# Softmax division moved to the context, rotated halves added on GpSimd, another order within a pair of heads

### What does this kernel compute?

```python
qkv = jnp.einsum('bsh,hf->bsf', x, wqkv).reshape(b, s, 3, H, D)
q, k, v = (qkv[:, :, 0], qkv[:, :, 1], qkv[:, :, 2])
...
q = rope_alternate(q, pos)      # first * cos - second * sin, second * cos + first * sin
k = rope_alternate(k, pos)
q = q / jnp.sqrt(jnp.float32(D)).astype(q.dtype)
logits = jnp.einsum('bqhd,bkhd->bhqk', q, k)
...
probs = jax.nn.softmax(logits + causal, axis=-1)
ctx = jnp.einsum('bhqk,bkhd->bqhd', probs, v).reshape(b, s, H * D)
return jnp.einsum('bsf,fh->bsh', ctx, wo)
```

### What does the change do?

The probabilities stay unscaled. At the end of a step GpSimd spreads the inverse sums of a pair into a tile of 128 x 512 (64 equal columns for each head and row group). TensorE transposes the four blocks of that tile in a new place `r` of the step after next, ScalarE copies the result into the tile of the context, and VectorE multiplies the context by it on its way out of PSUM. The addition of the rotated parts goes from VectorE to GpSimd. Two of the five banks of transposed probabilities, which VectorE copied, are copied by ScalarE; the copy of the context by ScalarE is gone. Transposes now wait for the last exponentials of their pair, and the places of a step have another order.

```diff
+            inv_wide = sb("r_inv_wide", [P, 2, N])
...
             TBANK = [[(0, 0)], [(1, 0)], [(0, 1), (0, 3)], [(1, 1), (1, 3)], [(0, 2), (1, 2)]]
-            T_ON_ACT = [True, False, True, False, False]
+            T_ON_ACT = [True, True, True, False, True]
+            SHARE = len(TBANK)
...
-            STEP = ["x", "s0", "f0", "q0", "s1", "t0", "t1", "q1", "v", "t2", "f1", "q2", "s2", "t3", "t4"]
+            STEP = ["x", "s0", "t0", "q0", "r", "f0", "s1", "t1", "t2", "q1", "f1", "v", "s2", "q2", "t3", "t4"]
             COS_LAG, SIN_LAG, ADD_LAG = 1, 2, 3
 
+            PKEYS = [(g - 1, int(place[1:])) if place[0] == "t" else (g - 2, SHARE) for g in range(B * HP + 2)
+                     for place in STEP if place[0] == "t" and 0 < g <= B * HP or place == "r" and g >= 2]
...
-            pring = Ring(sem, "rope_probT", 2, [(p, n) for p in range(HP) for n in range(5)])
+            pring = Ring(sem, "rope_probT", 2, PKEYS)
...
+                    elif what == "r" and second:
+                        turn(*second, SHARE)
...
                     def prob_transpose(b, p, n):
-                        if n in (0, 1):
-                            pe.wait_ge(s_prob, b * H + (2 * p + n + 1))
-                        pring.wait_empty(pe, (p, n), b)
+                        key = (b * HP + p, n)
+                        if n < 2:
+                            sring.wait_freed(pe, (p, NS - 1, n), b)
+                        if n == SHARE:
+                            pe.wait_ge(s_wide, b * HP + p + 1)
+                        pring.wait_empty(pe, key, 0)
+                        if n == SHARE:
+                            for t in range(TILES):
+                                ins = nc.tensor.transpose(PB[pring.slot(key)][:, t * P:(t + 1) * P],
+                                                          inv_wide[:, p % 2, t * P:(t + 1) * P], ident[:, :])
+                            pring.fill(ins, key)
+                            return
                         at = 0
                         for e, k in TBANK[n]:
                             for t in range(k, TILES):
-                                ins = nc.tensor.transpose(PB[pring.slot((p, n))][:, at:at + P],
+                                ins = nc.tensor.transpose(PB[pring.slot(key)][:, at:at + P],
                                                           prob[:, p % 2, e, OFF[t] + k * P:OFF[t] + (k + 1) * P],
                                                           ident[:, :])
                                 at += P
-                        pring.fill(ins, (p, n))
+                        pring.fill(ins, key)
...
-                            pring.wait_freed(pe, (p, n), b)
+                            pring.wait_freed(pe, (b * HP + p, n), 0)
...
                     def keep_probT(b, p, n):
-                        if T_ON_ACT[n]:
-                            pring.wait_full(act, (p, n), b)
+                        key = (b * HP + p, n)
+                        if n == SHARE:
+                            pring.wait_full(act, key, 0)
+                            pring.free(nc.scalar.activation(ctxT[:, p, :], PB[pring.slot(key)][:, :], ACT.Copy), key)
+                        elif T_ON_ACT[n]:
+                            pring.wait_full(act, key, 0)
                             e, k = TBANK[n][0]
-                            pring.free(nc.scalar.activation(probT[:, p % 2, e, OFFT[k]:OFFT[k] + 512],
-                                                            PB[pring.slot((p, n))][:, :], ACT.Copy), (p, n))
-
-                    def keep_ctx(b, p):
-                        cring.wait_full(act, p, b)
-                        cring.free(nc.scalar.activation(ctxT[:, p, :], CB[0][:, :], ACT.Copy), p)
+                            if n < 4:
+                                ins = nc.scalar.activation(probT[:, p % 2, e, OFFT[k]:OFFT[k] + 512],
+                                                           PB[pring.slot(key)][:, :], ACT.Copy)
+                            else:
+                                ins = nc.scalar.activation(probT[:, p % 2, :, OFFT[k]:OFFT[k] + 256],
+                                                           PB[pring.slot(key)][:, :].rearrange("p (a q) -> p a q", a=2),
+                                                           ACT.Copy)
+                            pring.free(ins, key)
...
-                    def by_sin(b, u, n):
-                        k = n - SIN_LAG
-                        if not 0 <= k < NQK:
-                            return
-                        g = item(b, u, k)
-                        pool.wait_ge(s_crossed[g % C], 16 * CROSSINGS * (g // C + 1))
-                        nc.gpsimd.tensor_tensor(crossed[:, g % C, :], crossed[:, g % C, :], rope_sb[:, 1, :], ALU.mult)\
-                            .then_inc(s_sin, 1)
-
-                    def begin():
-                        for n in range(len(PROJ)):
-                            by_sin(0, 0, n)
-
-                    def step(b, p, before, final):
-                        in_turn(b, p, before, final, lambda b, p, n: None, lambda b, p: None, lambda b, p, n: None,
-                                lambda b: None, by_sin,
-                                lambda k, j: ffn_pool(pool, k, j))
-                        if p == 2 and not final:
-                            norm.pool_rstd(pool, b + 1)
-                        if p < HP:
-                            for e in range(2):
-                                alone(pool, s_inv, b * H + (2 * p + e + 1))
-                                for t in range(TILES):
-                                    row = prob[:, p % 2, e, OFF[t]:OFF[t] + (t + 1) * P]
-                                    ins = nc.gpsimd.tensor_scalar(row, row, inv[:, p % 2, e, t:t + 1], 1.0, ALU.mult, ALU.mult)
-                                ins.then_inc(s_prob, 1)
-
-                    run_steps(pool, begin, step, lambda b: None)
-                    for j in range(PHASES):
-                        ffn_pool(pool, 2 * PAIRS - 1, j)
-
-                @block.vector
-                def _(dve):
-                    def src(j):
-                        return lambda t: xs(j, t)
-
-                    def side(k, j):
-                        if k >= PAIRS and j == 0:
-                            cring.wait_freed(dve, "out", 2 * (k - PAIRS) + 1)
-                        ffn_dve(dve, k, j)
-
                     def rotate(b, u, n):
                         k = n - ADD_LAG
                         if 0 <= k < NQK:
                             g = item(b, u, k)
                             w, i = PROJ[k]
-                            dve.wait_ge(s_cos, g + 1)
-                            dve.wait_ge(s_sin, g + 1)
-                            nc.vector.tensor_tensor((qT if w == "q" else kT)[:, u * HQ + i, :], by_cos[:, g % Y, :],
+                            pool.wait_ge(s_cos, g + 1)
+                            pool.wait_ge(s_sin, g + 1)
+                            nc.gpsimd.tensor_tensor((qT if w == "q" else kT)[:, u * HQ + i, :], by_cos[:, g % Y, :],
                                                     crossed[:, g % C, :], ALU.add).then_inc(s_rot, 1)
+                        k = n - SIN_LAG
+                        if 0 <= k < NQK:
+                            g = item(b, u, k)
+                            pool.wait_ge(s_crossed[g % C], 16 * CROSSINGS * (g // C + 1))
+                            nc.gpsimd.tensor_tensor(crossed[:, g % C, :], crossed[:, g % C, :], rope_sb[:, 1, :],
+                                                    ALU.mult).then_inc(s_sin, 1)
+
+                    def begin():
+                        for n in range(len(PROJ)):
+                            rotate(0, 0, n)
+
+                    def step(b, p, before, final):
+                        in_turn(b, p, before, final, lambda b, p, n: None, lambda b, p: None, lambda b, p, n: None,
+                                lambda b: None, rotate,
+                                lambda k, j: ffn_pool(pool, k, j))
+                        if p == 2 and not final:
+                            norm.pool_rstd(pool, b + 1)
+                        if p < HP:
+                            pool.wait_ge(s_inv, b * H + 2 * p + 2)
+                            if b * HP + p >= 2:
+                                pring.wait_full(pool, (b * HP + p - 2, SHARE), 0)
+                            nc.gpsimd.tensor_scalar(inv_wide[:, p % 2, :].rearrange("p (t e d) -> p t e d", t=TILES, e=2),
+                                                    inv[:, p % 2, :, :].rearrange("p e t -> p t e").unsqueeze(3)
+                                                    .broadcast_to([P, TILES, 2, DH]), 1.0, 1.0, ALU.mult, ALU.mult)                                .then_inc(s_wide, 1)
...
+                    def share_ctx(b, p):
+                        cring.wait_full(dve, p, b)
+                        pring.wait_freed(dve, (b * HP + p, SHARE), 0)
```

(52 more changed lines are left out.)

### What does the profiler show before the change?

How to read it: one execution, slowest core, us unless ns; L and a number is a source line. 1 busy time by engine, 2 the same in 40 slices (tenths; PEclk the granted TensorE clock), 3 DMA queues, 4 the chain that set the end, 5 groups by cost and what they waited for, 6 DMA issues and landing times.

```text
span 1608.1 us, 27568 instructions
## 1 busy us (share of the span) xinstructions
PE 1369.8 (85%) x10138; PEld 1033.3 (64%) x10138; DVE 987.3 (61%) x2360; ACT 728.2 (45%) x1872; POOL 627.6 (39%) x848
## 2 busy tenths in 40 slices
PE   5998998899989976788988889888889888899853
PEld 4776868687776863565756556656556656567542
DVE  2636455363646544887786786777687777776523
ACT  3333242423324213566465555655565564655511
POOL 1212132022304203655465465464555555454310
PEclk8999999999999995899999999999999999999985
DMA  5410000000000002111121111112111211111000
GB/s 179 77 52 14 1 1 1 1 1 1 1 1 1 1 1 61 45 46 35 27 53 40 25 43 41 34 46 54 27 33 47 52 35 34 40 35 33 14 0 14
DMA packets 42550, 50.25 MB, mean 31 GB/s; under 512 B 11761, under 2 KB 23857, under 8 KB 42033
## 3 DMA queue, kind: packets, MB, share of 16 engines
q1 hardware_dynamic: 40800, 47.17, 12.0%
q10 hardware_dynamic: 1616, 1.32, 0.3%
HBM read 10.70 MB, written 4.19 MB: 9 GB/s over the span
## 4 chain that ended last, share of the span: by engine, by line
PE 26%; DVE 16%; POOL 13%; issue 3%; ACT 3%; SPq 1%; DMA 0%; POOLq 0%; DVEq 0%; PEldq 0%; ACTq 0%
POOL r_prob L1685 11%; PE bank L1571 7%; PE bank L1554 5%; DVE r_ntop L1726 4%; PE bank L1535 4%; PE bank L1592 4%; PE bank L1518 2%; DVE r_probT L1745 2%; DVE r_probT L1747 2%; PE bank L1514 2%; DVE r_by_cos L1717 2%; ACT r_prob L1628 2%; DVE rows L224 1%; POOL r_crossed L1667 1%; SPq L1793 1%
## 5 line engine op out<-in xcount | busy, mean ns | idle before, releaser
L1628 ACT ACTIVATE r_prob<-bank,r_ntop 128x512 f32<-128x512 f32 (+3 forms) x512 | 264.0, 524 | 313.4 <-DVE r_ntop L1726 313.3
L1685 POOL TENSOR_SCALAR r_prob<-r_prob,r_inv 128x128 f32<-128x128 f32 (+3 forms) x512 | 287.5, 582 | 286.4 <-DVE r_inv L1736 286.1
L1726 DVE TENSOR_REDUCE r_ntop<-bank 128x1 f32<-128x512 f32 (+3 forms) x512 | 220.9, 483 | 126.3 <-PE bank L1540 124.8
L1535 PE MATMUL bank<-r_kT,r_qT 64*128 64x256 f32 (+1 forms) x1536 | 209.6, 384 | 74.3 <-ACT r_prob L1628 73.7
L1554 PE MATMUL bank<-ident,r_prob 128*128 128x128 f32 x1280 | 195.7, 287 | 48.0 <-POOL r_prob L1685 38.5
L1535 PEld LDWEIGHTS bank<-r_kT,r_qT 64*128 64x128 f32 x1536 | 141.5, 193 | 137.4 <-issue 134.7
L1667 POOL TENSOR_TENSOR r_crossed<-r_crossed,rope_sb 128x512 f32<-128x512 f32 x128 | 175.0, 1380 | 116.6 <-DMA r_crossed<-r_straight 116.6
L1554 PEld LDWEIGHTS bank<-ident,r_prob 128*128 128x128 f32 x1280 | 138.8, 143 | 81.4 <-POOL r_prob L1685 49.8
L1236 POOL TENSOR_TENSOR prob<-prob,inv 128x392 f32<-128x392 f32 x64 | 54.4, 849 | 346.1 <-DVE inv L1311 346.1
L1571 PE MATMUL bank<-r_probT,r_vals 128*64 128x512 f32 (+3 forms) x1024 | 154.2, 444 | 0.8 <-issue 0.8
L1319 DVE COPY z<-bank 128x512 f32<-128x512 f32 x128 | 81.4, 678 | 100.3 <-PE bank L1000 100.3
(11 more groups left out here) (239 smaller groups left out, 2322.9 us busy)
## 6 DMA issues: line engine op xcount, KB each, us to landing
r_crossed<-r_straight SPq DMA_DIRECT2D x512, 64.0 KB, 2.0
out_dram<-x SPq DMA_DIRECT2D x8, 256.0 KB, 2.7
wqkv_sb<-in_L_attn_a_w_qkv_dram SPq DMA_DIRECT2D x1, 1536.0 KB, 7.9
wide<-in_L_attn_b_wqkv_dram SPq DMA_DIRECT2D x3, 512.0 KB, 3.5
unmixed<-cmat SPq DMA_DIRECT2D x8, 128.0 KB, 3.1
wide<-unmixed SPq DMA_DIRECT2D x1, 1024.0 KB, 4.7
mixed<-wide SPq DMA_DIRECT2D x1, 1024.0 KB, 4.5
cmat<-mixed SPq DMA_DIRECT2D x8, 128.0 KB, 5.8
```

The source lines that it names most:

```text
L1535: nc.tensor.matmul(dst[e][:, at + lo:at + hi], qT[rows[e], p, t * P:(t + 1) * P], kT[rows[e], p, lo:hi], start=(lo == 0), stop=False, skip ...
L1628: ins = nc.scalar.activation(prob[:, p % 2, e, OFF[t]:OFF[t] + w], SB[sring.slot((p, n, e))][:, at:at + w], ACT.Exp, bias=ntop[:, p % 2, e ...
L1685: ins = nc.gpsimd.tensor_scalar(row, row, inv[:, p % 2, e, t:t + 1], 1.0, ALU.mult, ALU.mult)
L1726: ins = nc.vector.tensor_reduce(ntop[:, p % 2, e, t:t + 1], SB[sring.slot((p, n, e))][:, at:at + w], AX_X, ALU.max, negate=True)
```

### How fast was the old version?

| What | Before |
|---|---|
| Time, median of 3 runs | 1606.57 us (1605.19 to 1607.58) |
| Profiled execution: its own time, its span | 1609.84 us, 1608.1 us |
| Busy over the span: PE, PEld, DVE, ACT, POOL | 85%, 64%, 61%, 45%, 39% |
| Busy in 700 to 1500 us: PE, DVE, ACT, POOL | 697.9, 586.2, 457.2, 431.8 us |
| Scaling of the probabilities on POOL, 512 instructions | 287.5 us, 582 ns each |
| Chain that ended last: PE, DVE, POOL, ACT | 26%, 16%, 13%, 3% |

### What was predicted before the run?

TensorE was taken as near its bound in the rotary attention, waiting on exponentials and GpSimd's scaling. Waits 79 us less, minus 38 us of added transposes, gave about 41 us gain: 1568 us, range 1545 to 1595.

### Faster or slower?

Change in run time: -3.7%.

The changed kernel took 1547.05 us (median of 4 runs, 1542.88 to 1552.73) against 1607.07 us of the kernel before beside it (1605.19 to 1610.3): a ratio of 0.9627 with a 95% interval of 0.9584 to 0.9669, 60 us less. The profiled execution took 1542.88 us, its span is 1541.1 us.

The account below looks back on a forecast made before the run.

Parts of the forecast that it names:

- 79 us of waits less: TensorE in the rotary attention: 70 us of waits go over 57 pairs, which is 79 us over 64.
- GpSimd's scaling was on the way: Ahead of the transposes, TensorE's 30.4 us wait for GpSimd to scale the probabilities (700 to 1500 us) goes nearly whole.
- The score waits: TensorE's 65.5 us of waiting for ScalarE's exponentials to free a score bank (700 to 1500 us): some 40 go.
- more PE work between the groups of scores: Transposes, a projection and feed-forward work between score groups give maxima and exponentials more time; no size of its own.
- a lighter VectorE: VectorE, in the chain ahead of the exponentials, loses additions and copies, gains a multiply: 2.5 us less of 14.0 a pair.
- ScalarE's idle time for the two copies: ScalarE takes two more copies, 1.2 us a pair, and has idle time for them.
- The price of the transposes: Four added transposes a pair on TensorE cost 0.6 us, 38 us over 64 pairs.
- GpSimd's load: GpSimd swaps 4.5 us of scaling for two additions of about 1.4 us and one spreading pass: no heavier than before.
- The spreading pass: GpSimd's one added pass a pair, spreading the inverse sums, takes 1 to 1.5 us.
- The way to the other side: GpSimd's additions delay rotated q and k, score waits stay 65 us, transposes eat the rest: about 1612 us; slower, chance 0.08.

### Why was the prediction right in its direction and range, and where its sum was off?

The prediction was 1568 us, with 1545 to 1595, from a gain of about 41 us: 79 us of waits less and 38 us of transposes more. Measured were 1547 us, 2 us inside the lower end, and a gain of 60 us (67 us between the two profiled spans). Both terms were too large: against the two profiles the waits by 8 us (79 for 70.9 us less idle) and the transposes by 34 us (38 for 3.9 us more busy). The two errors pull opposite ways, so the gain was 26 us short and not 34.

**The cause.** The main cause of the shorter time is the new order of a pair, which the moved division makes possible. The whole change with only the old order put back took 1588.9 us, a ratio to the kernel before of 0.986 where the new order has 0.9627; from first to last scores it took 877.8 us against 835.3. The division alone, in the old order and with VectorE's work as before, took 1586.5 us, a ratio of 0.9844. The order alone, with the scaling left on GpSimd, took 1695.05 us, as PE then waited 159.8 us for the scaled probabilities. Division and order together, with VectorE's additions and copies back, took 1553.64 us, a ratio of 0.9654, and have practically all of the gain.

**GpSimd's scaling was on the way: right.** The prediction took the wait ahead of the transposes for lost time that would go nearly whole. It went from 38.5 us to nothing over the span. With the division alone the waits for exponentials did not grow into its place: they fell from 73.7 to 62.7 us.

**The score waits: size right, one of the two reasons wrong.** It expected some 40 of 65.5 us to go between 700 and 1500 us, and 38.0 went. It gave two reasons, more PE work between the groups of scores and a lighter VectorE. The first carries nearly all of it. In the old order PE had 0.7 us of projection and at times a slice of the feed-forward block between the first and second scores, while a maximum (0.68 us) and an exponential (0.68 us) had to free a bank; then it had 5 us of work between the second and third. With four transposes moved ahead of the second scores, and nothing else of the new order, waits there fell from 31 to 8 and the stretch of the scores became 27.1 us shorter: 11.0 us at those waits, 9.5 us at the transposes, which no longer stand close behind one another, and a part in busy time. The waits that went were short, mostly of 0.3 us; what is left at the second scores in the changed kernel are 11, and three of them, at the layer norm of the next batch, last 5.5 us each.

The second reason failed as the change has it. VectorE's busy time is 115 us less with its additions and copies moved away, and the stretch is 2.4 us shorter for it with the new order and 4.5 us longer with the old one. But that work went to ScalarE and GpSimd, which are in the loop too: in the old order the score waits fell by 8.8 us and the waits for ScalarE's copies rose by 5.5 us. No run takes work off VectorE without giving it to another engine, so what a lighter VectorE alone is worth stays open. ScalarE's idle time for the two copies, on which the prediction relied, was there in the new order (0.2 us of waits for its copies ahead of the transposes) and not in the old one (17.6 us).

**The price of the transposes: the term that was mis-sized.** The prediction put four transposes at 0.6 us a pair, 38 us in all. The 0.59 us came from one piece of a chain, which runs from end to end and depends on what stands ahead: in the changed kernel four transposes behind the scores have 0.58 us there, and the four new ones, behind a projection, 0.44. From the start of such four to the start of the next matmul it is 0.41 and 0.43 us in the same round. At 0.44 us they are 28 us in all, which is what PE's busy time rose by with the division alone (28.2 us). In the whole change it rose by 3.9 us only, as 24 us of it came back in the order. The trace counts a matmul as busy to its modelled end, 0.17 us or so beyond the start of a follower that need not wait (0.60 less 0.43 us in one group of four after), and a wait shorter than that shows as busy and not as idle. With 81 stops before the scores in the old order with the division alone and 20 in the changed kernel, such ends became fewer: 61 of them at 0.17 us are an estimate of 10 us. That short waits make up the rest of the 24 us is argued and not shown. Doing the four transposes twice cost 10.0 us of span, not 28. So the sum was 79 less 38, and the two profiles have 70.9 less idle and 3.9 more busy. On the pace, the Trainium skill says in "TensorE: Matmul & The Clock Gate", section "Step-by-step: what each phase is for", that the drain of one matmul overlaps the fill of the next, so that a stream goes faster than single latencies suggest. The trace agrees, with 273 ns recorded for one of these transposes and 0.44 us for four in the chain.

**GpSimd's load: right, with one price too high.** The additions were priced at 1.4 us and took 1337 and 1355 ns. The spreading pass was priced at 1 to 1.5 us and took 617 ns. GpSimd's busy time fell from 627.6 to 538.2 us.

**The way to the other side did not come.** It was that GpSimd's additions would make rotated q and k late and so leave the score waits at 65 us, for about 1612 us (its own terms, 34 us of waits less and 38 us of transposes more, give 1611). PE had no wait for rotated q or k in the trace after. The additions do disturb VectorE, whose cosine multiply went from 915 to 1015 ns, and which takes 751 ns with the additions back on VectorE in the new order. They also cost a little by a way that the prediction did not name: at the layer norm of the next batch they stand ahead of its GpSimd work, VectorE waits for that, and PE's three long stops before the second scores take 5.5 us each, against 4.1 us in the new order with the additions and two copies back on VectorE, 4 us in all.

### What carries over to other kernels?

When one engine goes through a fixed list of work and waits at two places for others, look first at how much of its own work stands between the request and the place that needs the answer, and even that out; taking load off the engine that answers can be worth little, as here where moving 115 us of it to two other engines changed the stretch by 2.4 us. A step that stands on the way (here a scaling by a sum that comes late) is worth moving to the far side of a linear operation also because it lets the order change: try the order with it, as here one alone gave 1.6% of the 3.7% and the other alone a loss. Before giving an engine more work, look for the places where its other results are awaited (here GpSimd's part of the layer norm). Price added matmuls by the distance of starts in a stream, not by their recorded length, and expect those that fall where the engine stops anyway to cost less.

### What did the runs show of the hardware that was not expected?

An addition of two 128x512 f32 tiles in SBUF takes GpSimd twice the time of VectorE (1278 ns median for k after, against 683 ns for k before), and the two stop one another. The timelines of the kernel after, of VectorE and then of GpSimd (start us, us, engine, line, what):

```profile
1017.50 0.78 DVE L1738 TENSOR_TENSOR r_by_cos<-r_straight,rope_sb 128x512 f32<-128x512 f32 x1
...
1029.92 1.78 DVE L1738 TENSOR_TENSOR r_by_cos<-r_straight,rope_sb 128x512 f32<-128x512 f32 x1
```

```profile
1017.68 1.73 POOL L1696 TENSOR_TENSOR r_crossed<-r_crossed,rope_sb 128x512 f32<-128x512 f32 x1
...
1029.89 1.27 POOL L1696 TENSOR_TENSOR r_crossed<-r_crossed,rope_sb 128x512 f32<-128x512 f32 x1
```

At 1017.5 VectorE is first, and GpSimd's multiply, whose median is 1.27 us, takes 1.73. At 1029.9 GpSimd is first by 0.03 us and VectorE's takes 1.78 us, ending 0.54 us after GpSimd's. The Trainium skill, "SBUF — State Buffer", section "SBUF: two separate sides", describes it as an exclusive lock of a shared pair of ports, for a VectorE operation with two SBUF inputs against a GpSimd one that reads SBUF: the one that starts first has it for the whole instruction. The trace agrees, by these two pairs.

The spreading pass, one operand of 128x512 read with broadcasting, took GpSimd 617 ns, less than half of its operation with two operands.
